# Row sums inverted and then scaled in place, u's block 4 scaled by itself with its low part on GpSimd, and one block's float16 made by VectorE in a strided order

### What is the reference?

```python
h = jnp.maximum(_layernorm(x, axis=-1), 0.0)
# inside the block, x is h
x_q = jnp.einsum('dc,bcn->bnd', wq, x)
x_k = jnp.einsum('dc,bcn->bdn', wq, x)
energy = jnp.einsum('bnd,bdm->bnm', x_q, x_k)
attn = jax.nn.softmax(energy, axis=-1)
attn = attn / (EPS + attn.sum(axis=1, keepdims=True))
x_v = jnp.einsum('dc,bcn->bdn', wv, x) + bv[None, :, None]
x_r = jnp.einsum('bdn,bnm->bdm', x_v, attn)
t = jnp.einsum('dc,bcn->bdn', wt, x - x_r) + bt[None, :, None]
t = (t - bn_mean) * rsqrt(bn_var + BN_EPS) * gamma + beta
block = x + jax.nn.relu(t)
# and the result is x_original + block
```

### What does the change do?

The float16 part of u is no longer made with a factor of 2 to the 15: the factor goes to the inverse row sums, which VectorE scales in place after the reciprocal, and the scaling of three row sums before it goes. For items after the first, u's block 4 is scaled by an instruction of its own ahead of blocks 5 to 7, and its low part is subtracted on GpSimd. The float16 part of probability block 2 is made by VectorE, which goes through the columns in the order 0, 512, 1, 513 and so on, and no longer by GpSimd. The order of the work of all four engines within an iteration is changed.

```diff
         def hi_written(b, n):
             if n == 2:
-                return pool_hi_done, b
+                return dve_hi_done, b
@@ attend
                         if m == 0 and n % HB == 0:
                             pe.wait_ge(ut_hi_done, PARTS * (b - 1) + n // HB + 1)
-                            pe.wait_ge(ut_lo_done, PARTS * (b - 1) + n // HB + 1)
+                            pe.wait_ge(fifth_lo_done if n else ut_lo_done, b)
@@ TensorE's loop
             for c in range(1, B):
-                energies(c, 0)
                 if has(c - 2):
                     attend(c - 2, T - 1)
+                energies(c, 0)
                 energies(c, 1)
                 attend(c - 1, 0)
                 attend(c - 1, 1)
                 energies(c, 2)
+                if has(c - 2):
+                    transform(c - 2, 1)
                 if has(c + 1):
                     project_q(c + 1)
-                if has(c - 2):
-                    transform(c - 2, 1)
                 energies(c, 3)
                 attend(c - 1, 2)
-                project_u(c, 0)
                 energies(c, 4)
                 attend(c - 1, 3)
+                project_u(c, 0)
                 energies(c, 5)
                 attend(c - 1, 4)
+                attend(c - 1, 5)
                 energies(c, 6)
-                transform(c - 1, 0)
                 project_u(c, 1)
                 energies(c, 7)
-                attend(c - 1, 5)
+                transform(c - 1, 0)
                 attend(c - 1, 6)
@@ VectorE
-                if b and g:
-
-                    plain = rowsum[:, b % 2, SPLIT:T]
-                    dve.tensor_scalar(plain, plain, 2.0 ** -SHIFT, None, ALU.mult).then_inc(down_done, 1)
-                    dve.wait_ge(down_done, b)
-                dve.reciprocal(ut[:, b % 2, blocks, P:W], rowsum[:, b % 2, blocks].rearrange("p (t a) -> p t a", a=1)
-                               ).then_inc(inv_done, 1)
+                inverse = ut[:, b % 2, blocks, P:W]
+                sums = rowsum[:, b % 2, blocks].rearrange("p (t a) -> p t a", a=1)
+                if b == 0:
+                    dve.reciprocal(inverse, sums).then_inc(inv_done, 1)
+                else:
+
+                    dve.reciprocal(inverse, sums).then_inc(row_inv_done, 1)
+                    dve.wait_ge(row_inv_done, 2 * (b - 1) + g + 1)
+                    dve.tensor_scalar(inverse, inverse, 2.0 ** SHIFT, None, ALU.mult).then_inc(inv_done, 1)
@@
-            def low_ut(b, g):
-                blocks = split_half(g)
-                dve.wait_ge(ut_hi_done, PARTS * (b - 1) + g + 1)
-                dve.scalar_tensor_tensor(ut_lo[:, b % 2, blocks, :], ut[:, b % 2, blocks, :], 2.0 ** SHIFT,
-                                         ut_hi[:, b % 2, blocks, :], ALU.mult, ALU.subtract).then_inc(ut_lo_done, 1)
+            def high_prob(b, n):
+
+                def turned(row):
+                    return row.rearrange("p (a n) -> p n a", a=2)
+
+                dve.wait_ge(prob_done, T * b + n + 1)
+                dve.tensor_copy(turned(prob_hi(b, n)), turned(wide[:, n, :])).then_inc(dve_hi_done, 1)
+
+            def low_ut(b):
+                dve.wait_ge(ut_hi_done, PARTS * (b - 1) + 1)
+                dve.tensor_tensor(ut_lo[:, b % 2, 0:HB, :], ut[:, b % 2, 0:HB, :], ut_hi[:, b % 2, 0:HB, :],
+                                  ALU.subtract).then_inc(ut_lo_done, 1)
@@ VectorE's loop
                 invert_rowsum(c - 1, 1)
                 if has(c - 2):
-                    low_ut(c - 1, 0)
+                    low_ut(c - 1)
+                    invert_colsum(c - 2, T - 2)
                 row_max(c, 0)
-                if has(c - 2):
-                    low_ut(c - 1, 1)
-                    invert_colsum(c - 2, T - 2)
+                if has(c + 2):
+                    aggregate(c + 2)
                 row_max(c, 1)
+                invert_colsum(c - 1, 0)
                 row_max(c, 2)
-                invert_colsum(c - 1, 0)
+                row_max(c, 3)
                 if has(c + 1):
                     split_q(c + 1)
-                row_max(c, 3)
-                if has(c + 2):
-                    aggregate(c + 2)
-                add_c(c, 0)
+                high_prob(c, 2)
                 row_max(c, 4)
                 invert_rowsum(c, 0)
                 invert_colsum(c - 1, 2)
                 row_max(c, 5)
+                add_c(c, 0)
+                invert_colsum(c - 1, 4)
                 row_max(c, 6)
+                row_max(c, 7)
                 add_c(c, 1)
-                row_max(c, 7)
-                invert_colsum(c - 1, 4)
@@ ScalarE
             def high_ut(b, g):
                 blocks = split_half(g)
-                act.wait_ge(ut_done, 2 * b + g + 1)
-                act.activation(ut_hi[:, b % 2, blocks, :], ut[:, b % 2, blocks, :], ACT.Copy,
-                               scale=2.0 ** SHIFT).then_inc(ut_hi_done, 1)
+                act.wait_ge(*((fifth_ut_done, b) if g else (ut_done, 2 * b + 1)))
+                act.activation(ut_hi[:, b % 2, blocks, :], ut[:, b % 2, blocks, :],
+                               ACT.Copy).then_inc(ut_hi_done, 1)
@@ ScalarE's loop
                     hidden_f32(c + 1)
-                    hidden_high(c + 1)
                 if has(c - 2):
                     high_ut(c - 1, 1)
+                if has(c + 1):
+                    hidden_high(c + 1)
                 softmax(c, 0)
                 if has(c - 2):
                     scale_z(c - 2, T - 2)
+                softmax(c, 1)
                 high_prob(c, 0)
-                softmax(c, 1)
+                scale_z(c - 1, 0)
+                softmax(c, 2)
                 if has(c + 1):
                     high_q(c + 1)
                 high_prob(c, 1)
-                softmax(c, 2)
+                softmax(c, 3)
                 if has(c - 2):
                     relu(c - 2, 1)
-                softmax(c, 3)
-                scale_z(c - 1, 0)
                 high_prob(c, 3)
                 softmax(c, 4)
                 scale_z(c - 1, 2)
                 softmax(c, 5)
                 high_prob(c, 4)
+                scale_z(c - 1, 4)
+                high_ut(c, 0)
                 softmax(c, 6)
+                softmax(c, 7)
                 relu(c - 1, 0)
-                high_ut(c, 0)
-                softmax(c, 7)
-                scale_z(c - 1, 4)
@@ GpSimd
-                blocks = slice(g * HB, (g + 1) * HB)
-                pool.tensor_tensor(ut[:, b % 2, blocks, 0:P], u_raw[:, blocks, :],
-                                   ut[:, b % 2, blocks, P:W].to_broadcast([P, HB, P]), ALU.mult).then_inc(ut_done, 1)
-
-            def high_prob(b, n):
-                pool.wait_ge(prob_done, T * b + n + 1)
-                pool.tensor_copy(prob_hi(b, n), wide[:, n, :]).then_inc(pool_hi_done, 1)
+                def scale(first, end):
+                    return pool.tensor_tensor(ut[:, b % 2, first:end, 0:P], u_raw[:, first:end, :],
+                                              ut[:, b % 2, first:end, P:W].to_broadcast([P, end - first, P]), ALU.mult)
+
+                if b and g:
+                    scale(HB, SPLIT).then_inc(fifth_ut_done, 1)
+                    scale(SPLIT, T).then_inc(ut_done, 1)
+                else:
+                    scale(g * HB, (g + 1) * HB).then_inc(ut_done, 1)
+
+            def low_fifth_ut(b):
+                pool.wait_ge(ut_hi_done, PARTS * b)
+                pool.tensor_tensor(ut_lo[:, b % 2, HB:SPLIT, :], ut[:, b % 2, HB:SPLIT, :], ut_hi[:, b % 2, HB:SPLIT, :],
+                                   ALU.subtract).then_inc(fifth_lo_done, 1)
@@ GpSimd's loop
                 scale_u(c - 1, 1)
+                if has(c - 2):
+                    low_fifth_ut(c - 1)
                 if has(c + 1):
                     low_hidden(c + 1)
                     add_hidden(c + 1)
+                if has(c + 2):
+                    layer_norm(c + 2)
                 low_prob(c, 0)
                 low_prob(c, 1)
+                low_prob(c, 2)
                 if has(c - 2):
                     finish(c - 2)
-                high_prob(c, 2)
-                low_prob(c, 2)
-                if has(c + 2):
-                    layer_norm(c + 2)
                 scale_u(c, 0)
                 low_prob(c, 3)
                 low_prob(c, 4)
```

More of the change, by code:

```diff
@@ L188, in gnn_block @@
         inv_done = sem("inv_done")
-        down_done = sem("down_done")
+        row_inv_done = sem("row_inv_done")
         u_raw_done = sem("u_raw_done")
@@ L208, in gnn_block @@
         ut_done = sem("ut_done")
+        fifth_ut_done = sem("fifth_ut_done")
         ut_hi_done = sem("ut_hi_done")
         ut_lo_done = sem("ut_lo_done")
+        fifth_lo_done = sem("fifth_lo_done")
         act_hi_done = sem("act_hi_done")
-        pool_hi_done = sem("pool_hi_done")
+        dve_hi_done = sem("dve_hi_done")
         pool_lo_done = sem("pool_lo_done")
@@ L766, in _ @@
                 row_max(c, 5)
+                add_c(c, 0)
```

(8 more changed lines are left out.)

### What did one profiled run look like?

How to read it: one execution, slowest core, us unless ns; L and a number is a source line. 1 busy time by engine, 2 the same in 40 slices (tenths; PEclk the granted TensorE clock), 3 DMA queues, 4 the chain that set the end, 5 groups by cost and what they waited for, 6 DMA issues and landing times.

```text
span 362.2 us, 9534 instructions; the slowest of 8 cores (358.7 to 362.2 us)
## 1 busy us (share of the span) xinstructions
PE 337.0 (93%) x3729; PEld 285.3 (79%) x3729; DVE 288.5 (80%) x662; ACT 315.6 (87%) x563; POOL 298.5 (82%) x255
## 2 busy tenths in 40 slices
PE   6653999999899999999999999999999999999995
PEld 2322898888788787888888787888788788898994
DVE  3996588888878888898888889898878887877511
ACT  2676699999999999999999999999999999979723
POOL 3365698999989998999999999999999899969701
PEclk9895899999999999999999999999999999999999
DMA  6547563858559474736748483748747350413031
GB/s 159 205 74 196 111 172 36 149 134 124 178 78 227 76 137 118 164 124 117 191 75 232 72 152 108 146 141 117 189 76 175 60 133 2 98 35 57 6 61 58
DMA packets 29134, 43.12 MB, mean 119 GB/s; under 512 B 3232, under 2 KB 21024, under 8 KB 29088
## 3 DMA queue, kind: packets, MB, share of 16 engines
q0 software_dynamic: 4320, 15.73, 27.9%
q1 hardware_dynamic: 24624, 26.68, 25.5%
q10 hardware_dynamic: 144, 0.09, 0.2%
HBM read 16.40 MB, written 26.08 MB: 117 GB/s over the span
## 4 chain that ended last, share of the span: by engine, by line
PE 75%; DMA 11%; DVE 6%; SPq 5%; issue 2%; ACT 0%; POOL 0%; DVEq 0%; POOLq 0%
PE zpsums L391 24%; PE energy L360 13%; PE zpsums L387 8%; PE zpsums L389 8%; PE zpsums L388 8%; DMA q_sta<-q_kept 7%; SPq L313 5%; DMA q_kept<-q_parts 3%; PE bank_a L454 3%; DVE energy L584 2%; PE bank_a L446 2%; PE bank_a L448 1%; PE bank_a L447 1%; PE bank_b L438 1%; PE bank_b L437 1%
## 5 line engine op out<-in xcount | busy, mean ns | idle before, releaser
L584 DVE TENSOR_SCALAR_CACHE_REDUCE energy<-energy,nbeta 128x1024 f32<-128x1024 f32 x126 | 161.6, 1283 | 27.6 <-PE energy L360 27.6
L998 POOL TENSOR_TENSOR prob_pair<-wide,prob_pair 128x1024 bf16<-128x1024 f32 x75 | 159.5, 2135 | 11.9 <-ACT prob_pair L816 9.1
L387 PE MATMUL zpsums<-ut_hi,prob_pair 128*128 128x129 f16 x595 | 108.9, 222 | 2.4 <-issue 2.3
L391 PEld LDWEIGHTS zpsums<-ut,prob 128*128 128x128 f32 x762 | 101.1, 192 | 9.9
L391 PE MATMUL zpsums<-ut,prob 128*128 128x129 f32 x762 | 109.0, 279 | 0.0
L388 PE MATMUL zpsums<-ut_lo,prob_pair 128*128 128x129 bf16 x595 | 108.9, 219 | 0.0
L389 PE MATMUL zpsums<-ut_hi,prob_pair 128*128 128x129 f16 x595 | 108.9, 220 | 0.0
L804 ACT ACTIVATE wide<-energy,nbias_up 128x1024 f32<-128x1024 f32 x75 | 83.7, 1116 | 9.5 <-DVE nbias_up L589 8.1
L360 PE MATMUL energy<-q_mov,q_sta 128*128 128x512 f16 x252 | 76.4, 387 | 12.8 <-DMA q_sta<-q_kept 9.2
L816 ACT ACTIVATE prob_pair<-wide 128x1024 f16<-128x1024 f32 x60 | 63.7, 1062 | 0.1
L387 PEld LDWEIGHTS zpsums<-ut_hi,prob_pair 128*128 128x128 f16 x595 | 57.9, 97 | 5.6 <-issue 3.8
(11 more groups left out here) (169 smaller groups left out, 516.1 us busy)
## 6 DMA issues: line engine op xcount, KB each, us to landing
x_sb<-in_x SPq DMA_DIRECT2D x15, 512.0 KB, 5.7
out_y<-x_sb SPq DMA_DIRECT2D x15, 512.0 KB, 6.5
out_y<-hid POOLq DMA_DIRECT2D x15, 512.0 KB, 5.5
out_y<-act_t POOLq DMA_DIRECT2D x15, 512.0 KB, 6.0
q_mov<-q_kept SPq DMA_DIRECT2D x60, 64.0 KB, 4.0
q_sta<-q_kept SPq DMA_DIRECT2D x60, 64.0 KB, 3.6
q_kept<-q_parts SPq DMA_DIRECT2D x15, 128.0 KB, 2.2
x_sb<-in_x SPq DMA_DIRECT2D x2, 256.0 KB, 3.9
```

Source lines behind the costliest of these rows:

```text
L387: pe.matmul(z, hi, ut_hi[:, b % 2, n, :], start=(n == first), stop=False)
L391: mm = pe.matmul(z, prob_f32(b, n)[:, cols], ut[:, b % 2, n, :], start=(n == first), stop=(n == last))
L584: lowest = dve.tensor_scalar(e_block(b, k)[:, :], e_block(b, k)[:, :], nbeta[:, :], None, ALU.mult, ALU.min, accum_out=nbias[:, k:k + 1])
L998: pool.tensor_tensor(prob_lo(b, n), wide[:, n, :], prob_hi(b, n), ALU.subtract).then_inc(pool_lo_done, 1)
```

### How fast was the old version?

| | before |
|---|---|
| time, median of 3 runs | 363.65 us (363.51 to 364.67) |
| the profiled execution's own time | 363.94 us |
| its span, the slowest of 8 cores | 362.2 us (358.7 to 362.2) |
| TensorE matmul (PE) busy | 337.0 us (93%) |
| TensorE weight load (PEld) busy | 285.3 us (79%) |
| VectorE (DVE) busy | 288.5 us (80%) |
| ScalarE (ACT) busy | 315.6 us (87%) |
| GpSimd (POOL) busy | 298.5 us (82%) |
| chain that ended last, by engine | PE 75%, DMA 11%, DVE 6%, SPq 5%, issue 2% |

### What was predicted before the run?

The prediction took TensorE, busy 93% of the span, as the bound, with nearly full ScalarE capping the gain. From 363.65 us it took 3 for the gap and 0.5 for q: 360.2 us, range 356.6 to 364.2.

### Did it help?

Run time went up by 17.4%.

The changed kernel takes 426.66 us, median of 6 runs (425.62 to 428.34), against 363.58 us before (363.22 to 364.67): a ratio of 1.174, with a 95% interval of 1.172 to 1.176. It is 63 us slower, where 360.2 us was forecast. In some executions the cores of one half of the chip run at a lower clock and take longer; the times compared here are of the others, save for the last experiment, whose three executions were all of that kind.

A forecast was written before the change was run, and what follows sets the result against it.

The forecast's parts named there:

- the price of the strided cast: VectorE's cast of probability block 2: 1 to 1.5 us strided, set against about 1 us of subtraction removed.
- its slow case: q comes later by 0.7 us more than the energies do, in 13 iterations: about 369.8 us; chance of slower 0.13.
- the scaling of the inverse row sums in place: On VectorE, an extra scaling that costs about 0.2 us and replaces another.
- the 1.31 us cast: The float16 cast of probability block 2 leaves GpSimd; counted among the work off the path.
- The rest I take as off the path: All changes other than the gap at u's block 4 were taken as off the path, q as even or 0.5 us won.
- The gap at u's block 4: Where attend's matmuls reach u's block 4: ready about 0.7 us earlier, gap gone, 2.3 to 3.8 us, about 3 in sum.
- q was a wash: q is made later, but the next energies also go behind an attend of about 1.5 us: even, perhaps 0.5 us won.

The follow-up runs named there:

- the last experiment: The changed kernel with the send put back early and the strided cast made by a VectorE multiplication that keeps a running minimum: 429.59 us.

### Why was the prediction wrong?

**The outcome and its cause.** The change made the kernel 63 us slower (426.66 against 363.58 us) by two of its parts. With block 2's float16 cast made in contiguous order the kernel took 379.0 us; with the send of the item before put back ahead of block 2's low part it took 390.4 us; with both 363.6 us, a ratio of 0.9987 (0.9965 to 1.001) to the kernel before. So the strided order costs 390.4 - 363.6 = 26.8 us where the send is early, and 426.7 - 379.0 = 47.6 us where it is late: it is the main cause. The late send costs 15.5 us by itself, and 36.3 us beside the strided cast. The strided cast alone, put into the kernel before, took it to 404.1 us. (The 390.4 and the 404.1 us are of one execution each.)

**The step that failed: the price of the strided cast.** The prediction took a contiguous VectorE cast of half the size, 0.424 us, and allowed 1 to 1.5 us for the whole in the strided order, to be set off against about 1 us of subtraction that left VectorE. In the changed kernel the cast's shortest was 2.82 us and its mean 3.39 us; in contiguous order, with both parts undone, the mean was 0.713 us. So the order gave VectorE 15 x 2.7 = 40 us more to do, in front of the row minima of the next energies. ScalarE's softmax waited 37.1 us for those minima in the changed kernel, 9.5 us with the cast contiguous, and 8.1 us before. The prediction named no rival in which the cast was dearer: its slow case was the transfer of q. A number from another access order is no bound for this one. A smaller term was short too: the scaling of the inverse row sums in place was put at 0.2 us and takes 0.648 us in the changed kernel, twice an item, and 0.347 us with both parts undone; the one that it replaced took 0.543 us, once an item.

**A step that was missing: GpSimd stands still meanwhile.** The prediction took the 1.31 us cast off GpSimd as pure gain. GpSimd's busy time rose from 298.5 to 319.3 us instead; with the cast contiguous it was 295.3 us. In the trace a cast that began at 92.57 us, 0.47 us into a GpSimd subtraction, lasted 4.32 us: 1.67 us until the subtraction ended and 2.65 us after. Where GpSimd's instruction came second, it was the longer one: two subtractions from 224.11 us, behind a cast that began at 223.82 us, took 6.50 us, where two in the kernel before took 4.22 us. The Trainium skill, page "SBUF — State Buffer", section "Who interferes with whom", says that a copy or cast of VectorE in a two-port mode and a GpSimd instruction exclude each other for the whole instruction, whichever starts first; this trace agrees, with 4.32 and 6.50 us, though no trace shows the mode. With the strided walk made by an instruction that keeps a running minimum, GpSimd's subtractions stayed at 2.13 us; but that walk took 4.73 us, and no core of that kernel took less than 410.4 us. So the long walk costs tens of us without GpSimd standing still, and how the changed kernel's loss divides between the two stays open.

**A second missing step: the send.** "The rest I take as off the path" included moving the send of an earlier item's result behind one more subtraction on GpSimd, and the prediction didn't price it. ScalarE's relu for the next item writes the tile that this send reads, so it waits for the landing. Before, a send issued at 188.26 us, 4.9 us ahead of the load of x, with a median of 6.0 us to landing, had 1.3 us left before the relu at 195.60 us, and the wait was 0.2 us in the whole run. After, the send leaves within about a microsecond of the load and the copy of x, and takes a median of 8.8 us (that these slow it is not shown: no run moved them); the relu waited 40.4 us in 14 iterations, and all that ScalarE does next waits with it: the hidden passes, u's float16 part, and so the attention matmuls (25.9 us). With the cast contiguous and the send late the wait was 27.3 us, and it reached TensorE by another way: ScalarE's copy of q came late, and the energies waited 21.7 us for q's transfer, against 9.2 us before. With the send early and the cast strided the relu waited 9.4 us; with both undone not at all. That the two together cost 20.8 us more than the sum of each fits these waits (the cast delays the GpSimd work that the send stands behind), but no run takes that sum apart.

**What was right.** The gap at u's block 4 goes as described: scaled by itself, converted between the hidden passes and subtracted on GpSimd (0.415 us, where VectorE took 0.996), it is ready in time: with the two costly parts undone, none was left of the 2.3 us that the matmuls lost there, and 0.2 us of the 3.8 us of their weight loads. Also q was a wash, as taken, once the send was early: 9.6 us of waits there against 9.2 us before. But the 3.5 us that the prediction added up, 3 for the gap and 0.5 for q, did not come even then: that kernel was 0.13% under the one before, and its interval (0.35% under to 0.1% over) leaves no room for 3.5 us, which is 1%. TensorE's waits between 30 and 345 us were 1.9 us shorter in the profiled executions (9.6 against 11.5 us) and the span 1.8 us (360.4 against 362.2 us), so the gap was sized too high; one execution of each doesn't say by how much.

### What carries over to other kernels?

Price an instruction by a row with the same walk through memory; where none exists, put the worst one you can defend into the range, above all on an engine that feeds the next matmul. Before a send is moved down an engine's order, look for the instruction that waits for its landing, and for its slack: 1.3 us of slack in a fixed order turned into waits of up to 5.3 us. Undo suspected parts one by one and together: the two here cost 63.1 us together and 42.3 us as the sum of each, and one undo alone would have sized either wrongly.

### What did the runs show of the hardware?

A VectorE cast of 128x1024 from float32 to float16 took 0.68 us at the shortest in contiguous order, and 2.82 us at the shortest in the order 0, 512, 1, 513, both begun while GpSimd was idle. The same order took 4.73 us in the form that keeps a running minimum. The Trainium skill, page "SBUF — State Buffer", section "Door 1: The DMA port swizzle", says that each access that crosses to a new 16-byte line pays a penalty; in this order every element lies on another line than the one before, and the four times longer cast agrees with that, though no run varies the stride or tells the strided reads from the strided writes.

The strided cast also stretched GpSimd's issue of a transfer where it fell on one, as when it was put alone into the kernel before: from a mean of 0.87 to 2.73 us.
